# Attention of a two-block image network on one core: value sections at one place each, one normalisation an image, maxima five ahead, keys loaded from GpSimd's queue

## The chip, the cores and the metric

The kernel runs on one core of a Trainium2 chip. The time is device microseconds (us) from launch to end, the median of several runs; one more execution is taken by the hardware profiler, and its trace is what is read below. The engines have programs of their own and meet at semaphores: TensorE (PE; its weight loads PEld), VectorE (DVE), ScalarE (ACT), GpSimd (POOL) and SP, which here only issues DMAs.

## The reference

Sixteen images of 16 x 16 pixels and 192 channels pass a gated convolution, a quantised feed-forward layer, self-attention with 12 heads of 16 channels and relative positions, and a mixture of one shared and three routed experts. The change lies in the attention:

```python
attn_bias = (rel_h[:, :, :, :, None] + rel_w[:, :, :, None, :]).reshape(b * nH, hw, hw)
attn = jnp.einsum('bqd,bkd->bqk', q, k) * scale + attn_bias
attn = jax.nn.softmax(attn, axis=-1)
out = jnp.einsum('bqk,bkd->bqd', attn, v)
...
return out @ proj_w + proj_b
```

## The kernel before

The stages follow each other: convolution, feed-forward, the inputs of the attention (four rounds of four images, in which queries, keys, values and position terms are made and written to a DRAM tensor `qk_rows`), the attention, and the experts (MoE). The order within a stage is written out by hand: every engine has a `step` for an image, with twelve places, one for a head, and the table `WHEN` says at which place the other work of an image stands.

At place i of image b TensorE makes the scores of head i (`score`, from a ring of three banks) and, `AHEAD` heads ahead, the product whose row maxima the softmax needs (`maximum`, two banks). With `AHEAD` 4 the maxima of image b+1 end at place 7, and those of image b+2 begin at place 8, which is where the operands of image b+2 must have come. The maxima are transposed (`maxima_rows`, L1765), negated on ScalarE (`negate`), and their row is loaded by SP into the queries' tile `qa` (`load_maxima`); score 0 of the next image waits for it. Around this stand, each at its place:

- `values`: probabilities times values for four heads, as one section in two halves (kt 0 and 1), four matmuls on float32 data each. The sections are `values0`, `values1` of image b and `values2` of image b-1. ScalarE empties them (`evacuate`).
- `out_tokens` transposes the result back to tokens (two calls), VectorE divides by the sum of the softmax (`norm`, once for each call), `out_channels` transposes again, `out_T` (ScalarE) and `out_low` (VectorE) split it into a high and a low float16 part, and `project` multiplies; VectorE adds the result to x (`residual`).

`qa` (queries) and `ka` (keys) have three slots. SP loads the operands of image b+2 at the start of image b: six DMAs for the queries and their position terms, four for the keys (`load_operands`, all on L410). For images 0 to 2 it does so between the rounds of the inputs stage; the maxima of image 0 and the first of image 1 are made during the last round (`first_maximum`). GpSimd adds the projection's bias to x (`add_proj_b`), copies the values of an image into `Vb` (`copy_values`) and splits two pieces of the experts' weights an image (`split_piece`, `load_piece`), with DMAs of its own queue. SP also writes the position terms of a round to `qk_rows`, in 32 DMAs; the source lies where the probabilities will, so exponential 10 of image 0 waits for the last of these.

Of the kernel before, what the change touches and what calls it, by code (L numbers as in the profile page):

```python
# [5 lines left out]
ALU = mybir.AluOpType  # L6
# [6 lines left out]
P = 128  # L13
# [16 lines left out]
QB = 4  # L30
# [101 lines left out]
def build(nc, a, out, qk_rows):  # L132
    ctx = ExitStack()
    with ctx:
# [3 lines left out]
        def sem(name):  # L138
            return ctx.enter_context(nc.semaphore(name))
# [200 lines left out]
        rel_in, late_in = sem("rel_loaded"), sem("late_weights_loaded")  # L340
        stage_in = [sem(f"stage_loaded{i}") for i in range(STAGES)]
        qkv_hi, qkv_ready = sem("qkv_high_ready"), sem("qkv_weights_ready")
# [14 lines left out]
        g_share, g_gate, g_own = sem("g_share"), sem("g_gate"), sem("g_own")  # L357
        g_wsum, g_mixb, m_eff = sem("g_wsum"), sem("g_mixb"), sem("m_eff")
        bias_steps, bias_ready = sem("bias_steps"), sem("bias_rows_ready")
        m_bd = [[sem(f"m_bd{g}{part}") for part in range(2)] for g in range(2)]  # L360
# [12 lines left out]

        operands = [sem(f"operands_loaded{i}") for i in range(RING)]
        m_filled, m_drained, s_filled, s_drained = sem("max_filled"), sem("max_drained"), sem("score_filled"), sem("score_drained")
# [20 lines left out]
        def parts(name, n, k, half):  # L396
# [7 lines left out]
            return wgu[:, 2 * k, cols], wgu[:, 2 * k + 1, cols], MI  # L404


        @block.sync
        def _(sp):
# [46 lines left out]

            load(stage[:, 0, :], a["qkv"][0:P, :], stage_in[0])
            load(stage[0:REST, 1, :], a["qkv"][P:C, :], stage_in[1])
            load(stage[REST:P, 1, :], a["qkv"][P:C, :], stage_in[1])

# [27 lines left out]

            def load_operands(b, o):

                def heads(buf, row, kinds, first):  # L490

                    for m in range(first // TH, (first + HEADS - 1) // TH + 1):
                        begin, end = max(first, m * TH), min(first + HEADS, (m + 1) * TH)
                        load(buf[row * HD:(row + kinds) * HD, o, begin - first:end - first, :],
                             qk_rows[m, 0:kinds * HD, begin - m * TH:end - m * TH, bass.ds(b * PX, PX)], operands[o])

                heads(qa, 0, 1, 0)
                heads(qa, 1, 2, 0)
                for m in range((HEADS - 1) // TH + 1):
                    count = min(HEADS - m * TH, TH)  # L500
                    load(qa[KROWS:QROWS, o, m * TH:m * TH + count, :],
                         rel_rows(m)[0:count, :, :, bass.ds(b * PX, PX)].rearrange("h k c x -> (k c) h x"), operands[o])
                heads(ka, 0, 2, HEADS)
                heads(ka, 2, 1, HEADS)

# [7 lines left out]
            for b in range(RING - 1):  # L513
                load_operands(b, b)

            for it in range(RING - 1, B // QB):
                write_inputs(it, it == B // QB - 1)
                if it == RING - 1:
                    load_operands(RING - 1, RING - 1)

            def step(b, o, ahead):
                if ahead > 1 and not (isinstance(b, int) and b == 0):
                    sp.wait_ge(s_filled, b * HEADS)
                    load_operands(b + 2, (o + 2) % RING)
# [28 lines left out]
        def _(gp):  # L553
# [54 lines left out]
            gp.wait_ge(bias_steps, 4)  # L608
            gp.tensor_copy(bias_rows[0:1, :], bias_hi[0:1, :]).then_inc(bias_ready, 1)
            gp.wait_ge(bias_ready, 1)  # L610
            gp.tensor_copy(bias_rows[32:33, :], bias_mid[32:33, :]).then_inc(bias_ready, 1)
            gp.wait_ge(bias_ready, 2)
            gp.tensor_tensor(bias_rows[64:65, :], bias_rest[64:65, :], bias_mid[64:65, :], ALU.subtract).then_inc(bias_ready, 1)
            gp.wait_ge(bias_ready, 3)

# [162 lines left out]
        def _(dve):  # L778
# [131 lines left out]
            for g in range(2):  # L910
                for part, taps in enumerate(TAP_PARTS):
                    for e in range(EXPERTS):
                        w, ws = weff[:, g, taps, :], weffe[:, e, taps, :]
                        if e == 0:
                            dve.tensor_scalar(w, ws, gw[:, 0, g:g + 1], None, ALU.mult).then_inc(m_eff, 1)
                        else:
                            dve.wait_ge(m_eff, EXPERTS * (2 * g + part) + e)
                            dve.scalar_tensor_tensor(w, ws, gw[:, e, g:g + 1], w, ALU.mult, ALU.add).then_inc(m_eff, 1)

                    dve.wait_ge(m_eff, EXPERTS * (2 * g + part + 1))  # L920
                    for b in range(GB // 2):
                        last = dve.tensor_scalar(wbd[:, g, taps, b, :], weff[:, g, taps, :], mask[:, b:b + 1], None, ALU.mult)
                    last.then_inc(m_bd[g][part], 1)
                if g == 0:
                    dve.wait_ge(g_wsum, 1)
                    dve.tensor_scalar(mixb[:, :], gsum[:, :], convl_b[:, 0:1], None, ALU.mult).then_inc(g_mixb, 1)

# [194 lines left out]

            def norm(b, qt):

                dve.wait_ge(t_filled[qt], 2 * b + 1)
                o = t_bank[qt][:, 0:3 * P].rearrange("p (h d) -> p h d", d=2 * HD)
                dve.reciprocal(oinv[:, qt, :], o[:, :, HD]).then_inc(o_inv, 1)
                dve.wait_ge(o_inv, 2 * b + qt + 1)
                dve.tensor_tensor(on[:, qt, :, :], o[:, :, 0:HD], oinv[:, qt, :].unsqueeze(2).broadcast_to([P, HEADS, HD]),
                                  ALU.mult).then_inc(t_drained[qt], 1)  # L1130

# [31 lines left out]
            def step(b, o, tail, ahead):  # L1163
                for i in range(HEADS):
# [3 lines left out]
                    elif ahead > 1:  # L1168
                        maximum(b + 2, (o + 2) % RING, i - HEADS + AHEAD)
                    if tail and i in WHEN["out_tokens"]:  # L1170
                        norm(b - 1, WHEN["out_tokens"].index(i))
                    if tail and i == WHEN["out_low"]:
# [71 lines left out]
            def moe(n, u, before, following):  # L1244
                for j in range((1 + ROUTED) * MT):
# [7 lines left out]
                    if not before:  # L1253

                        if j == 0:
                            norm(B - 1, 0)
                            norm(B - 1, 1)
                        if j == 1:
# [28 lines left out]
        def _(act):  # L1287
# [21 lines left out]
            def qkv_highs():  # L1309

                for k in range(2):
                    act.wait_ge(stage_in[k], 16 * (1 + k))
                    act.activation(wqkv[:, 2 * k, :], stage[:, k, :], ACT.Copy).then_inc(qkv_hi, 1)
# [45 lines left out]
            for g in range(2):  # L1359
                for part, taps in enumerate(TAP_PARTS):  # L1360
                    if g == part == 1:
                        act.wait_ge(g_mixb, 1)
                        mixed(0)
# [190 lines left out]
        def _(pe):  # L1554
# [72 lines left out]
            def conv2(b):  # L1627
                pe.wait_ge(c_mixT, b // GB + 1)
                if b == 0:
                    pe.wait_ge(w2_ready, 1)  # L1630
                    pe.wait_ge(bias_ready, 3)
                past(pe, c_res, b - 2)
# [215 lines left out]
            def out_tokens(b, qt, n):  # L1848

                pe.wait_ge(z_drained, n)  # L1850
                if not (isinstance(b, int) and b == 0):
                    pe.wait_ge(t_drained[qt], (3 - qt) * b)
                for g in range(3):
# [3 lines left out]
            def out_channels(b):  # L1857
                pe.wait_ge(t_drained[0], 3 * b + 1)
                pe.wait_ge(t_drained[1], 2 * b + 1)
                for first, rows, x0 in ((0, P, 0), (TH, REST, PX)):  # L1860
# [90 lines left out]
            def moe(n, u, before, following):  # L1951
                for j in range((1 + ROUTED) * MT):
# [24 lines left out]
                    if not before:  # L1977
# [9 lines left out]
                        if j == 3:  # L1987
                            pe.wait_ge(t_drained[1], 2 * B)
                    if e and m == 1:
# [68 lines left out]
```

## Time and profile before

| | us |
|---|---|
| median of three runs | 797.8 (794.31 to 799.03) |
| profiled execution | 794.54 |
| its span, first to last instruction | 792.7 |
| TensorE busy in the span | 736.9 (93%) |
| VectorE, ScalarE, GpSimd busy | 513.1, 450.2, 280.2 |

The profile counts an engine as busy while an instruction of its own runs; a matmul's end is modelled, so starts are the safer thing to read. A line number in it is that of the program text; a helper's line stands for all its callers. Times in the rows are from the start of the span.

### The profile page before, as it was taken

How to read it: one execution, taken by the hardware profiler on the slowest of the kernel's cores; microseconds unless marked ns; L12 is line 12 of the kernel's file. 1: busy time of each engine (PE TensorE's matmuls, PEld its weight loads, DVE VectorE, ACT ScalarE, POOL GpSimd, SP SyncE). 2: the span in 40 equal slices, each digit the busy share in tenths (PEclk: the TensorE clock that was granted, in tenths of full speed). 3: DMA queues.
4: the chain of work that ended last, by engine and by line, in shares of the span. 5: the costliest groups of instructions: out<-in, count | busy, mean ns of one | idle time of the engine just before them, and what ended most of it. 6: DMA issues, size and time to landing. Idle time of an engine off the chain costs nothing.

```text
span 792.7 us, 17524 instructions
## 1 busy us (share of the span) xinstructions
PE 736.9 (93%) x6082; PEld 483.8 (61%) x6083; DVE 513.1 (65%) x1286; ACT 450.2 (57%) x805; POOL 280.2 (35%) x388
## 2 busy tenths in 40 slices
PE   7998676899999989999999999999999999999997
PEld 4786354587787745555555546666665666565665
DVE  6889699856548567888888755545545454545443
ACT  5774799646433466677677663535354444444452
POOL 6437256200261234433321013343434333334332
PEclk8999799988779699999999999999999999999999
DMA  8400000066676754444434000000000000000000
GB/s 241 111 2 1 0 1 0 1 184 159 109 210 167 172 125 111 127 109 103 118 102 92 9 2 1 21 1 21 1 6 15 0 20 0 20 0 20 0 21 21
DMA packets 60996, 48.04 MB, mean 61 GB/s; under 512 B 8136, under 2 KB 51976, under 8 KB 60940
## 3 DMA queue, kind: packets, MB, share of 16 engines
q1 hardware_dynamic: 59124, 43.10, 21.6%
q0 software_dynamic: 1824, 4.33, 2.0%
q8 instruction: 27, 0.44, 0.2%
q14 instruction: 21, 0.16, 0.1%
HBM read 28.40 MB, written 17.83 MB: 58 GB/s over the span
## 4 chain that ended last, share of the span: by engine, by line
PE 67%; DVE 11%; DMA 5%; ACT 5%; SPq 5%; issue 5%; POOL 1%; DVEq 0%; ACTq 0%; POOLq 0%
PE S L1722 14%; PE Z L1722 13%; PE S L1929 11%; PE S L1803 7%; SPq L410 5%; PE Z L1843 4%; PE T L1748 3%; PE S L1831 2%; DMA qa<-negm 2%; DMA ka<-qk_rows 2%; DVE xn L1159 2%; PE S L1619 2%; PE Z L1574 1%; PE Z L1831 1%; PE S L1854 1%
## 5 line engine op out<-in xcount | busy, mean ns | idle before, releaser
L765 POOL TENSOR_TENSOR hl<-hf,hh 128x512 f16<-128x512 f32 x96 | 111.0, 1156 | 216.1 <-ACT hh L1536 216.1
L1048 DVE TENSOR_REDUCE mx<-T 128x2 f32<-128x512 f32 x192 | 128.2, 688 | 33.0 <-PE T L1748 31.8
L1722 PE MATMUL S<-T,wgu 128*128 128x512 f16 x480 | 111.5, 379 | 0.0
L1722 PE MATMUL Z<-T,wgu 128*128 128x512 f16 x480 | 111.4, 379 | 0.0
L1536 ACT ACTIVATE hh<-hf 128x512 f16<-128x512 f32 x96 | 60.5, 630 | 80.8 <-DVE hf L1250 80.8
L1929 PE MATMUL S<-wdown,hh 128*128 128x192 f16 x744 | 86.7, 246 | 0.0
L1250 DVE TENSOR_TENSOR hf<-Z,sg 128x512 f32<-128x512 f32 x48 | 33.0, 687 | 76.5 <-ACT sg L1532 65.2
L1499 ACT ACTIVATE prob<-S 128x512 f32<-128x512 f32 x128 | 71.1, 591 | 19.9 <-PE S L1831 16.8
L1748 PE MATMUL T<-ka,qa 112*128 112x256 f16 x384 | 75.5, 278 | 5.7 <-DMA ka<-qk_rows 3.8
L1722 PEld LDWEIGHTS S<-T,wgu 128*128 128x128 f16 x480 | 46.4, 98 | 53.4 <-DVE hf L1250 1.7
L1722 PEld LDWEIGHTS Z<-T,wgu 128*128 128x128 f16 x480 | 46.1, 98 | 49.2
L1929 PEld LDWEIGHTS S<-wdown,hh 128*128 128x128 f16 x744 | 64.2, 98 | 7.3
L1532 ACT ACTIVATE sg<-Z 128x512 f32<-128x512 f32 x48 | 28.5, 594 | 69.7 <-PE Z L1722 69.7
L1250 DVE TENSOR_TENSOR hf<-S,sg 128x512 f32<-128x512 f32 x48 | 33.1, 689 | 53.4 <-ACT sg L1532 53.3
L1843 PE MATMUL Z<-prob,Vb 128*17 128x256 f32 x768 | 59.9, 385 | 0.4 <-ACT negm L1439 0.4
L1803 PE MATMUL S<-qk,wrel 128*128 128x64 f16 x768 | 58.6, 245 | 0.0
L1803 PEld LDWEIGHTS S<-qk,wrel 128*128 128x128 f16 x768 | 57.2, 110 | 0.4
L1831 PE MATMUL S<-qa,ka 124*128 124x256 f16 x256 | 49.7, 278 | 3.9 <-DMA qa<-negm 1.8
L1929 PE MATMUL S<-wdown,hl 128*128 128x192 f16 x372 | 51.0, 246 | 0.0
L1241 DVE SCALAR_TENSOR_TENSOR x<-S,comb,x 128x192 f32 (+1 forms) x92 | 34.1, 413 | 20.7 <-PE S L1929 20.5
L1748 PEld LDWEIGHTS T<-ka,qa 112*128 112x128 f16 x384 | 35.2, 99 | 17.8 <-DVE mx L1048 7.1
L1499 ACT ACTIVATE prob<-Z 128x512 f32<-128x512 f32 x64 | 38.1, 595 | 12.4 <-PE Z L1831 10.8
(269 smaller groups left out, 1296.0 us busy)
## 6 DMA issues: line engine op xcount, KB each, us to landing
qk_rows<-rel SPq DMA_DIRECT2D x128, 64.0 KB, 2.0
qk_rows<-qk SPq DMA_DIRECT2D x12, 512.0 KB, 4.8
qa<-qk_rows SPq DMA_DIRECT2D x32, 128.0 KB, 3.0
qa<-qk_rows SPq DMA_DIRECT2D x16, 256.0 KB, 3.7
x<-in_x SPq DMA_DIRECT2D x8, 384.0 KB, 4.8
out<-x SPq DMA_DIRECT2D x7, 384.0 KB, 2.6
qa<-qk_rows SPq DMA_DIRECT2D x32, 64.0 KB, 2.6
ka<-qk_rows SPq DMA_DIRECT2D x32, 64.0 KB, 3.1
```

The source lines that it names most:

```text
L410: sp.dma_start(dst, src).then_inc(s, 16)
L765: gp.tensor_tensor(hl[:, e % 2, m, :], hf[:, m, :], hh[:, e % 2, m, :], ALU.subtract).then_inc(h_lo, 1)
L1048: dve.tensor_reduce(mx[:, o, :, h], m_ring[h % 2].rearrange("p (t k) -> p t k", t=2), AX.X, ALU.max).then_inc(m_drained, 1)
L1250: dve.tensor_tensor(hf[:, m, :], g_ring[j % 2][1], sg[:, j % 2, :], ALU.mult).then_inc(g_drained, 1)
L1499: act.activation(prob[:, i, :], s_ring[i % 3], ACT.Exp, scale=HD ** -0.5).then_inc(s_drained, 1)
L1536: act.activation(hh[:, e % 2, m, :], hf[:, m, :], ACT.Copy).then_inc(h_hi, 1)
L1722: last = pe.matmul(dst, lhsT, rhs, start=(n == 0), stop=(n == len(parts) - 1))
L1748: last = pe.matmul(m_ring[h % 2][:, qt * PX:(qt + 1) * PX], qa[0:QROWS, o, h, qt * P:(qt + 1) * P], ka[0:QROWS, o, h, :], start=True, stop ...
L1803: last = pe.matmul(blk, wrel[:, w, d, r, :], qv[k], start=(n == 0), stop=(n == 2))
L1831: last = pe.matmul(s_ring[h % 3][:, kt * PX:(kt + 1) * PX], ka[0:SROWS, o, h, kt * P:(kt + 1) * P], qa[0:SROWS, o, h, :], start=True, stop ...
L1843: last = pe.matmul(z_bank[h % 4 * 2 * HD:h % 4 * 2 * HD + HD + 1, 0:PX], Vb[:, o, kt, h, :], prob[:, h, kt * PX:(kt + 1) * PX], start=(kt ...
L1929: last = pe.matmul(d_bank[half][:, t * C:(t + 1) * C], h[:, e % 2, m, tok], wdown[:, w, e, m, :], start=(k == m == 0), stop=(k == 2 and m ...
```

## The change

`AHEAD` goes from 4 to 5. In `WHEN` each section of values is at one place instead of two neighbouring ones (1, 5 and 9), the token transposes, the maxima's rows and the low part are a place earlier. `norm` waits for both token transposes and does one reciprocal and one product for 24 head columns instead of two for 12. SP loads the queries alone, and GpSimd loads the keys: those of images 0 to 2 behind `add_proj_b`, later ones ahead of `copy_values` and the weight pieces. Some semaphores of earlier stages are merged into one.

```diff
-AHEAD = HEADS // 3
+AHEAD = 5
...
-WHEN = {"values2": (1, 2), "out_tokens": (4, 5), "values0": (5, 6), "out_channels": 7, "out_low": 9, "maxima_rows": 8,
-        "project": (11, 11), "values1": (10, 11)}
+WHEN = {"values2": (1, 1), "out_tokens": (3, 4), "values0": (5, 5), "out_channels": 7, "out_low": 8, "maxima_rows": 7,
+        "project": (11, 11), "values1": (9, 9)}
...
+        def load_heads(engine, buf, b, o, row, kinds, first, done):
+
+            for m in range(first // TH, (first + HEADS - 1) // TH + 1):
+                begin, end = max(first, m * TH), min(first + HEADS, (m + 1) * TH)
+                engine.dma_start(buf[row * HD:(row + kinds) * HD, o, begin - first:end - first, :],
+                                 qk_rows[m, 0:kinds * HD, begin - m * TH:end - m * TH, bass.ds(b * PX, PX)]).then_inc(done[o], 16)
...
-            def load_operands(b, o):
...
-                heads(qa, 0, 1, 0)
-                heads(qa, 1, 2, 0)
+            def load_queries(b, o):
+
+                load_heads(sp, qa, b, o, 0, 1, 0, queries)
+                load_heads(sp, qa, b, o, 1, 2, 0, queries)
...
-                heads(ka, 0, 2, HEADS)
-                heads(ka, 2, 1, HEADS)
...
+            def load_keys(b, o):
+
+                load_heads(gp, ka, b, o, 0, 2, HEADS, keys)
+                load_heads(gp, ka, b, o, 2, 1, HEADS, keys)
+
+            gp.wait_ge(qk_out, QK_OUT)
+            for b in range(RING):
+                load_keys(b, b)
             gp.wait_ge(w_hi, 2)
...
             for b in range(RING, B):
+                gp.wait_ge(s_filled, (b - 2) * HEADS)
+                if b == RING:
+                    gp.wait_ge(qk_out, QK_OUT * (B // QB))
+                load_keys(b, b % RING)
+                copy_values(b, b % RING)
                 for i in range(done, min(done + PIECES_AN_IMAGE, len(LATE_PIECES))):
...
-                copy_values(b, b % RING)
...
+            def norm(b):
+
+                for qt in range(2):
+                    dve.wait_ge(t_filled[qt], 2 * b + 1)
+                o = S[0][:, :].rearrange("p (t x) -> p t x", t=2)[:, :, 0:3 * P].rearrange("p t (h d) -> p t h d", d=2 * HD)
+                dve.reciprocal(oinv[:, :, :], o[:, :, :, HD]).then_inc(o_inv, 1)
...
-                    pe.wait_ge(operands[o], (third + 1) * (16 * 10))
+                    pe.wait_ge(queries[o], (third + 1) * (16 * 6))
+                    pe.wait_ge(keys[o], (third + 1) * (16 * 4))
```

Where the instructions stand now. First TensorE at places 0 to 2 of an image, before: a score writes S1 or Z from `qa` and `ka`, a maximum writes T0 or T1, and values write Z from `prob` and `Vb`.

```order
L1831 MATMUL S1<-qa_118,ka_119 128x256 x2
L1748 MATMUL T0<-ka_119,qa_118 128x256 x2
L1831 MATMUL S1<-qa_118,ka_119 128x256 x2
L1748 MATMUL T1<-ka_119,qa_118 128x256 x2
L1843 MATMUL Z<-prob_124,Vb_117 17x256 x4
L1831 MATMUL Z<-qa_118,ka_119 128x256 x2
L1748 MATMUL T0<-ka_119,qa_118 128x256 x2
L1843 MATMUL Z<-prob_124,Vb_117 17x256 x4
```

The same places of TensorE in the changed program:

```order
L1842 MATMUL S1<-qa_118,ka_119 128x256 x2
L1759 MATMUL T1<-ka_119,qa_118 128x256 x2
L1842 MATMUL S1<-qa_118,ka_119 128x256 x2
L1759 MATMUL T0<-ka_119,qa_118 128x256 x2
L1854 MATMUL Z<-prob_124,Vb_117 17x256 x8
L1842 MATMUL Z<-qa_118,ka_119 128x256 x2
```

The two halves of the section are one run of eight now, and no score or maximum stands between them.

Second, TensorE from place 7 on, before: `on` is the normalised result that `out_channels` transposes, `mx` holds the maxima that `maxima_rows` transposes into Z.

```order
L1863 MATMUL S0<-ident,on_127 128x128 x2
L1863 MATMUL S0<-ident,on_127 64x128 x2
L1831 MATMUL Z<-qa_118,ka_119 128x256 x2
L1748 MATMUL T0<-ka_119,qa_118 128x256 x2
L1765 MATMUL Z<-ident,mx_120 12x128 x2
```

The same stretch in the changed program, up to the values of place 9:

```order
L1873 MATMUL S0<-ident,on_127 128x128 x2
L1873 MATMUL S0<-ident,on_127 64x128 x2
L1776 MATMUL Z<-ident,mx_120 12x128 x2
L1842 MATMUL Z<-qa_118,ka_119 128x256 x2
L1759 MATMUL T1<-ka_119,qa_118 128x256 x2
L1842 MATMUL S1<-qa_118,ka_119 128x256 x2
L1759 MATMUL T0<-ka_119,qa_118 128x256 x2
L1854 MATMUL Z<-prob_124,Vb_117 17x256 x8
```

The maxima's transposes stand right behind those of `out_channels`, ahead of the score and the maximum of place 8.

Third, GpSimd behind the bias additions, before: the low part of the projection's weights, then the values of image 0.

```order
L697 ISA
L697 TENSOR_TENSOR x<-x,proj_b 128x768
L701 REGISTER_ALU
L701 COMPARE_AND_BRANCH
L705 TENSOR_TENSOR wproj<-projs_99,wproj 128x2x192 [waits rel_proj_high]
L713 TENSOR_TENSOR carry_g<-negone 128x1 [waits in_drained]
```

The same place of GpSimd in the changed program:

```order
L695 ISA
L695 TENSOR_TENSOR x<-x,proj_b 128x768
L699 REGISTER_ALU
L699 COMPARE_AND_BRANCH
L411 DMA ka_119<-qk_rows 32x4x256 [waits qk_written]
L411 DMA ka_119<-qk_rows 32x8x256
L411 DMA ka_119<-qk_rows 16x4x256
L411 DMA ka_119<-qk_rows 16x8x256
```

Between the bias additions and the projection's weights there are now the key loads of images 0, 1 and 2, four DMAs each.

## Rows read from the trace of the kernel before

**Rows 1.** Images 1 to 14, busy us: PE, PEld, DVE, ACT, POOL; clock, DMA.

```profile
279.00:451.00 172.00, 165.10 (x1648) 95.58 (x1648) 138.85 (x267) 119.96 (x256) 54.35 (x103) 1.00 0.41 102
```

**Rows 2.** Timeline of TensorE: start, length, line, operation; idle before, and releaser.

```profile
279.16 0.39 PE L1831 MATMUL S<-qa,ka 124*128 124x256 f16 x2 [1.75 <-ACT prob L1499]
...
378.64 0.39 PE L1831 MATMUL S<-qa,ka 124*128 124x256 f16 x2
...
379.09 0.38 PE L1831 MATMUL S<-qa,ka 124*128 124x256 f16 x2
379.31 0.38 PE L1748 MATMUL T<-ka,qa 112*128 112x256 f16 x2
379.62 0.63 PE L1843 MATMUL Z<-prob,Vb 128*17 128x256 f32 x8
380.18 0.39 PE L1831 MATMUL Z<-qa,ka 124*128 124x256 f16 x2
...
386.54 0.38 PE L1765 MATMUL Z<-ident,mx 128*12 128x128 f32 x2
...
390.64 0.39 PE L1831 MATMUL S<-qa,ka 124*128 124x256 f16 x2 [0.17 <-DMA qa<-negm]
...
450.56 0.61 PE L1831 MATMUL S<-qa,ka 124*128 124x256 f16 x4 [0.53 <-DMA qa<-negm]
...
463.22 1.06 PE L1843 MATMUL Z<-prob,Vb 128*17 128x256 f32 x16
464.21 0.65 PE L1722 MATMUL T<-wroute,T 128*128 128x3 f16 x20
```

**Rows 3.** Waits from image 1 on: us in total, times, longest.

```profile
PEld S L1871 <- DVE o L1136: 4.0, 14, 0.7
PE T L1748 <- DMA ka<-qk_rows: 3.8, 5, 1.7
```

**Rows 4.** Timeline of ScalarE: image 0, and one clean image.

```profile
278.45 0.60 ACT L1499 ACTIVATE prob<-S 128x512 f32<-128x512 f32 x1 [2.70 <-DMA qk_rows<-rel]
...
387.18 0.36 ACT L1439 ACTIVATE negm<-Z 12x256 f16<-12x256 f32 x1
```

**Rows 5.** Timeline of SP's queue in the same image.

```profile
377.10 4.15 SPq L410 DMA_DIRECT2D qa<-qk_rows  x6
381.43 2.58 SPq L410 DMA_DIRECT2D ka<-qk_rows  x4
387.56 0.87 SPq L410 DMA_DIRECT2D qa<-negm  x1
```

**Rows 6.** Timeline of VectorE: one normalisation of two.

```profile
383.14 0.22 DVE L1127 RECIPROCAL oinv<-S 128x12 f32<-128x12 f32 x1
383.39 0.36 DVE L1129 TENSOR_TENSOR on<-S,oinv 128x192 f32<-128x192 f32 x1
```

**Rows 7.** DMA issues of the run: count, KB each, median us to landing.

```profile
qa<-qk_rows SPq DMA_DIRECT2D x32, 128.0 KB, 3.0
qa<-qk_rows SPq DMA_DIRECT2D x16, 256.0 KB, 3.7
...
ka<-qk_rows SPq DMA_DIRECT2D x32, 64.0 KB, 3.1
...
late_stage<-in_gu POOLq DMA_DIRECT2D x16, 96.0 KB, 2.4
```

**Rows 8.** GpSimd's own DMA issues in the attention stage: busy us, mean ns.

```profile
L725 POOL DMA_DIRECT2D late_stage<-in_down x8 | 5.3, 657 | 2.4 <-POOL wdown L743 1.8 <-POOL wroute L743 0.6
...
L733 POOL DMA_DIRECT2D late_stage<-in_gu x8 | 4.3, 536 | 2.4 <-POOL wgu L743 2.4
```

**Rows 9.** Timeline of GpSimd: the last addition of the projection's bias.

```profile
230.51 1.81 POOL L697 TENSOR_TENSOR x<-x,proj_b 128x768 f32 x1
```

**Rows 10.** Weight loads of TensorE at the first maximum of image 0.

```profile
235.65 0.15 PEld L1748 LDWEIGHTS T<-ka,qa 112*128 112x128 f16 x1 [0.28 <-issue]
```

**Rows 11.** Landing of GpSimd's weight pieces (late_stage).

```profile
DMA to landing us min/median/max: 1.8/2.6/4.5
```

More of the change, by code:

```diff
@@ L340, in build @@
         rel_in, late_in = sem("rel_loaded"), sem("late_weights_loaded")
-        stage_in = [sem(f"stage_loaded{i}") for i in range(STAGES)]
+        qkv_in = sem("qkv_loaded")
         qkv_hi, qkv_ready = sem("qkv_high_ready"), sem("qkv_weights_ready")
@@ L372, in build @@
         qk_out, rel_out = sem("qk_written"), [sem(f"rel_written{d}") for d in range(2)]
-        operands = [sem(f"operands_loaded{i}") for i in range(RING)]
+        queries, keys = [sem(f"queries_loaded{i}") for i in range(RING)], [sem(f"keys_loaded{i}") for i in range(RING)]
         m_filled, m_drained, s_filled, s_drained = sem("max_filled"), sem("max_drained"), sem("score_filled"), sem("score_drained")
@@ L454, in _ @@
             load(projs[REST:P, 1, :], a["proj_w"][P:C, :], late_in)
-            load(stage[:, 0, :], a["qkv"][0:P, :], stage_in[0])
-            load(stage[0:REST, 1, :], a["qkv"][P:C, :], stage_in[1])
-            load(stage[REST:P, 1, :], a["qkv"][P:C, :], stage_in[1])
+            load(stage[:, 0, :], a["qkv"][0:P, :], qkv_in)
+            load(stage[0:REST, 1, :], a["qkv"][P:C, :], qkv_in)
+            load(stage[REST:P, 1, :], a["qkv"][P:C, :], qkv_in)
             sp.wait_ge(f_res, FFN_DONE)
@@ L486, in write_inputs @@
                                  rel[h * HD:(h + 1) * HD, d, :, m, :], rel_out[d])
-            def load_operands(b, o):
[L490 to L495, printed above, removed]
-                heads(qa, 0, 1, 0)
-                heads(qa, 1, 2, 0)
+            def load_queries(b, o):
+                load_heads(sp, qa, b, o, 0, 1, 0, queries)
+                load_heads(sp, qa, b, o, 1, 2, 0, queries)
                 for m in range((HEADS - 1) // TH + 1):
@@ L501, in load_operands @@
                     load(qa[KROWS:QROWS, o, m * TH:m * TH + count, :],
-                         rel_rows(m)[0:count, :, :, bass.ds(b * PX, PX)].rearrange("h k c x -> (k c) h x"), operands[o])
-                heads(ka, 0, 2, HEADS)
-                heads(ka, 2, 1, HEADS)
+                         rel_rows(m)[0:count, :, :, bass.ds(b * PX, PX)].rearrange("h k c x -> (k c) h x"), queries[o])
             def load_maxima(b, o):
@@ L513, in _ @@
             for b in range(RING - 1):
-                load_operands(b, b)
+                load_queries(b, b)
             for it in range(RING - 1, B // QB):
@@ L608, in _ @@
             gp.wait_ge(bias_steps, 4)
[L609 to L614, printed above, removed]
+            gp.tensor_copy(bias_rows[0:1, :], bias_hi[0:1, :]).then_inc(bias_steps, 1)
+            gp.wait_ge(bias_steps, 5)
+            gp.tensor_copy(bias_rows[32:33, :], bias_mid[32:33, :]).then_inc(bias_steps, 1)
+            gp.wait_ge(bias_steps, 6)
+            gp.tensor_tensor(bias_rows[64:65, :], bias_rest[64:65, :], bias_mid[64:65, :], ALU.subtract).then_inc(bias_steps, 1)
+            gp.wait_ge(bias_steps, 7)
             def output_bias():
@@ L1169, in step @@
                         maximum(b + 2, (o + 2) % RING, i - HEADS + AHEAD)
-                    if tail and i in WHEN["out_tokens"]:
-                        norm(b - 1, WHEN["out_tokens"].index(i))
+                    if tail and i == WHEN["out_tokens"][1]:
+                        norm(b - 1)
                     if tail and i == WHEN["out_low"]:
@@ L1361, in _ @@
                     if g == part == 1:
-                        act.wait_ge(g_mixb, 1)
+                        act.wait_ge(g_wsum, 2)
                         mixed(0)
```

32 lines of the change are left out of this document (13 added, 19 removed).

## The prediction

> **What bounds the kernel now.** I first read the busy time by stage, to see which stage the change touches and which engine fills it. The attention stage of images 1 to 14 is 172 us of the span, and TensorE is busy for 165 of them at a full granted clock, with VectorE at 139, ScalarE at 120 and GpSimd at 54 [rows 1]. A gain there must come out of TensorE's own program, or out of the 7 us in which it stands. Next I took TensorE's timeline for one image that nothing disturbs. It runs from score 0 at 378.64 to the next score 0 at 390.64, so 12.0 us; a score and a maximum together take 0.45 (378.64 to 379.09), of which the score is 0.22 (379.09 to 379.31) and the maximum as much [rows 2]. Image 1 starts at 279.16 and image 15 at 450.56: 171.4 us for 14 images, 12.24 each [rows 2]. So 14 x 0.24 = 3.4 us are not in the clean step. The list of waits says what they are, 3.8 us for the keys' load in five places, and it shows a wait of the clean step as well: in the weight loads, 4.0 us in 14 places for VectorE's low part ahead of the projection [rows 3].
>
> A second loop runs beside TensorE's. The transposed maxima (L1765) start at 386.54, ScalarE negates them at 387.18 to 387.54, SP issues their row at 387.56, and score 0 of the next image starts at 390.64 after a wait of 0.17 for just that row [rows 2, 4, 5]. From score 0 it is 7.90 to the transposes, 0.64 + 0.36 on ScalarE and 3.10 for the row: 12.0 again. TensorE's order and this loop are equally long, so a change that shortens one alone gains nothing.
>
> **Values in one place.** Each of the three sections is now eight matmuls on end instead of two times four. Apart, a half begins 0.09 after the maximum before it could hand over (379.31 + 0.22 = 379.53, start 379.62) and occupies 0.56 until the next score (380.18), so two cost 1.30 [rows 2]. The trace has one such pair on end, at the start of the MoE stage: 463.22 to 464.21, so 0.99 and with the entry 1.08 [rows 2]. I take 0.22 for each of three merges, 0.66 an image; the bounds are 0 (the pair only drains later) and 0.66.
>
> **Maxima five ahead, rows at place 7, low part at 8.** The maxima keep their number. The transposes of the rows move up by one place (0.45) and have two merged sections ahead of them (0.44): 7.90 - 0.89 = 7.01. On ScalarE they now stand straight behind the two copies of out_T instead of behind another exponential. With 0.36 for the copy and the same 0.64 ahead of it, the negation ends at 8.01, and with 3.10 for the row the loop closes at 11.1. TensorE's own order is 12.0 - 0.66 for the merges - 0.17 for the row's wait - 0.29 for the projection's (4.0 / 14), since the low part is a place earlier: 10.9. What comes new is VectorE. Its low part, two operations of some 0.4, now stands between the reductions of places 8 and 9 and starts when the reduction of place 8 is done, some 8.5 after score 0; the reduction of place 9 (0.6) so ends at about 9.95, and its bank is wanted again at place 11, which TensorE reaches at about 9.85. I bound that wait by 0 and 0.25. So the loop of the rows ends last, at 11.1, with TensorE at 10.9 to 11.15 close behind it, and I take **11.2** an image. Ends: 11.0 and 11.6 (half of the merges lost).
>
> **One normalisation.** Two reciprocals of 0.22 and two products of 0.36 [rows 6] become one of each over twice the elements. It saves at most two starts, about 0.3 us of VectorE an image. VectorE is busy for 81% of the stage [rows 1], and its result is wanted at place 7, three places later. I cost it at nothing: the cover is the 0.45 of places 5 and 6 and the values between; without it the saving is still 0.3 at most.
>
> **Keys from GpSimd's queue.** SP issues six query DMAs in 4.15 us and then four key DMAs in 2.58 [rows 5]. That ends at 384.01, 6.9 after the first query; the last of the four starts 0.6 before and lands 3.1 later [rows 7], about 9.4 after the start, which is why place 8 waits for it. Both queues now start on the same count of finished scores. The queries' last issue starts 3.5 after the first and lands 3.0 to 3.7 later [rows 7]: 6.5 to 7.2. The four key DMAs are GpSimd issues of 0.54 to 0.66 [rows 8] and land after 2.4 (96 KB from this queue) to 3.1 (64 KB of keys from SP's) [rows 7], so by 5.3. The first maximum that needs them is at place 7 now: seven places of 0.45, two sections of 1.08, two token transposes of 0.33 and a score are 6.2 after score 0, and the load, which began 1.54 ahead of score 0 (377.10 to 378.64), begins 0.65 less ahead, since half a section has left the end of the step: 0.9, so 7.1 in all. That just covers it, so the keys' 3.8 us go; what is next late is the queries, by 0 to 0.1. On GpSimd the waiting instruction has the copy of the values and two weight pieces behind it, which are wanted an image later at the earliest; TensorE and the maxima wait for the loads alone.
> So 14 images: 171.4 - 14 x 11.2 = **-14.6** (ends -17.4 and -9.0). The last image has no maxima and gets the merges alone, partly under its exponentials: **-0.4** (0 to -0.66).
>
> A rule that speaks against this move is on the Trainium skill's page SBUF — State Buffer, section "SBUF: two separate sides": while VectorE holds the shared port pair in a two-port mode, GpSimd can't write the descriptors of a DMA of its own queue. Here GpSimd's issues last 0.54 and 0.66 in the mean with VectorE busy for 81% of the stage [rows 1, 8], so the trace does not agree so far; by the rule the second rival below would come.
>
> **The first keys.** Images 0 to 2 used to be loaded by SP long before they are needed. Now they stand behind the last projection bias on GpSimd, which ends at 230.51 + 1.81 = 232.32 [rows 9]. The first maximum loads its weights at 235.65 [rows 10], so 3.3 us later. Start 0.2, three issues of 0.6, a landing of 2.9 (between the 2.4 and 3.1 above) [rows 7, 8]: 237.2, so TensorE stands 1.6. Ends: 0.1 with three issues of 0.54 and the shortest landing of GpSimd's queue, 1.8 [rows 11], and 3.3 with 0.66 and its longest, 4.5 [rows 11], since the DMA engines are busy with SP's writes there. It lies on the path: from this unit on everything follows TensorE, down to SP's 32 writes of the position rows, whose end holds exponential 10 of image 0 for 2.70 until 278.45 [rows 4], and with it the start of image 1. That wait is the reason why image 0 itself gains nothing. **+1.6.**
> By the fit on the Trainium skill's page DMA: Bandwidth & Descriptors, section "Anatomy of one DMA — SWDGE (gpsimd) path" (2.0 us and a part for the bytes), the last 64 KB would take 2.15 and the wait would be about 0.85, an estimate that would lower the sum by 0.75; the trace's 2.4 for 96 KB lies 0.2 above that fit.
>
> The merged semaphores, and the weights' one wait for both halves, are in stages before, on counters that are long full: nothing.
>
> **Sum.** 794.54 for the profiled execution - 14.6 - 0.4 + 1.6 = 781.1. The median of the runs, 797.8, stands 3.3 above that execution, so I forecast 784.4, rounded 784.5, 1.7% faster.
>
> **Rivals.** 1. The time freed on TensorE comes back as waits for VectorE and ScalarE: empty places now follow each other at 0.45, while a reduction and an exponential take 0.5 to 0.6 each. The loops' near equality speaks for it, the ring of three scores and two maxima and the 19% that VectorE is free against it. A step of 11.75: -6.9 - 0.1 + 1.6, so 792.4.
> 2. The keys come late in every image. It decides from a landing of 8.1 us after the start on (7.1 + 13.4 / 14). If VectorE's work holds up GpSimd's issues to 2.0 each, three times rows 8, the keys land at 0.2 + 6.0 + 2.9 = 9.1; place 7 waits 2.0, the step is 13.2, and 14 x 0.96 + 1.6 - 0.4 = +14.6: 812.4, slower than before. For it: GpSimd has weight pieces and their DMAs between; against it the issue times above.
> 3. The change doesn't do what it says: a section on end costs as much as two halves. Step 11.6, -9.0 + 1.6 = 790.4. Against it the one pair in the trace, which is followed by another kind of matmul than here.
>
> **Chances.** Forecast 0.66 (779 to 789 by the ends of step and first wait), rival 1 0.18, rival 3 0.09, rival 2 0.07. The range of 8 in 10 goes from 777 to 794: a step of 11.0 with a short first wait gives 780, and the runs scatter by some 3 (794.31 to 797.8); the high end takes in rivals 1 and 3, the former with a first wait at its longest. A measurement tells some 1% from no change, 789.8 here: faster 0.72 (the forecast but for its upper edge, and the lower parts of rivals 1 and 3), within 1% 0.21, slower 0.07.
>
> **What would show it.** The values' group on TensorE with starts 0.99 apart for sixteen records; score 0 of successive images 11.2 apart; no wait for the keys in the loop, but one of 1 to 2 us for them at the very first maximum, on GpSimd's DMAs issued from 232.4 on; image 1 starting 1.6 later than 279.16. The forecast is wrong if place 7 waits for queries or keys, if waits of TensorE for the reductions exceed 0.3 an image, or if the row of the maxima still ends the step at 11.5 or more.

## The result, and the profile after

The changed kernel takes 800.12 us (median of 20 runs, 798.0 to 807.43), the kernel before 793.99 in the same comparison (20 runs): a ratio of 1.0077, 95% interval 1.0056 to 1.0098. It is 0.8% slower, where 1.7% faster was forecast, and lies outside the range of 777 to 794. The profiled execution took 798.63 (span 796.8), against 794.54 before.

First the attention stage as a whole, images 1 to 14 as in [rows 1]:

```profile
279.00:451.00 172.00, 154.43 (x1644) 102.37 (x1645) 133.48 (x235) 115.85 (x253) 87.00 (x162) 1.00 0.62 104
```

TensorE has 10.7 us less work than in [rows 1], but the stage is as long, so the work that left came back as idle time. The DMA engines are busy for 0.62 of it instead of 0.41, at the same GB/s. The timeline of TensorE answers to [rows 2]; one image, and the ends of the stage:

```profile
140.92 0.60 PE L1721 MATMUL T<-ident,xn 128*128 128x128 f32 x4
235.50 0.58 PE L1759 MATMUL T<-ka,qa 112*128 112x256 f16 x2 [1.34 <-DMA ka<-qk_rows]
279.58 0.39 PE L1842 MATMUL S<-qa,ka 124*128 124x256 f16 x2 [1.76 <-DMA qa<-negm]
391.23 0.39 PE L1842 MATMUL S<-qa,ka 124*128 124x256 f16 x2
392.21 1.06 PE L1854 MATMUL Z<-prob,Vb 128*17 128x256 f32 x16
393.20 0.39 PE L1842 MATMUL Z<-qa,ka 124*128 124x256 f16 x2
398.67 0.39 PE L1759 MATMUL T<-ka,qa 112*128 112x256 f16 x2 [1.12 <-DMA qa<-qk_rows]
399.33 0.38 PE L1776 MATMUL Z<-ident,mx 128*12 128x128 f32 x2
403.54 0.39 PE L1842 MATMUL S<-qa,ka 124*128 124x256 f16 x2
450.85 0.61 PE L1842 MATMUL S<-qa,ka 124*128 124x256 f16 x4 [0.43 <-DMA qa<-negm]
464.08 0.65 PE L1732 MATMUL T<-wroute,T 128*128 128x3 f16 x20
```

From score 0 to score 0 it is 12.31 (391.23 to 403.54). The first maximum of place 7 waits 1.12 for the queries, and the transposes of the maxima, which stand behind it, start 8.10 after score 0, not 7.01. From image 1 to image 15 it is 171.27 (279.58 to 450.85), where [rows 2] has 171.40. The list of waits shows the same in thirteen of the images, in place of the keys of [rows 3]:

```profile
PE T L1759 <- DMA qa<-qk_rows: 15.2, 13, 1.5
```

The queues in that image (SP's own, and GpSimd's issues), for [rows 5, 8]:

```profile
390.27 2.63 SPq L411 DMA_DIRECT2D qa<-qk_rows  x4
390.37 2.19 POOL L411 DMA_DIRECT2D ka<-qk_rows  x4 [5.64 <-PE Z L1842]
393.08 1.40 SPq L417 DMA_DIRECT2D qa<-qk_rows  x2
400.46 0.88 SPq L417 DMA_DIRECT2D qa<-negm  x1
```

The landings, for [rows 7] (count, KB each, median us from issue):

```profile
qa<-qk_rows SPq DMA_DIRECT2D x32, 128.0 KB, 4.6
qa<-qk_rows SPq DMA_DIRECT2D x16, 256.0 KB, 4.9
ka<-qk_rows POOLq DMA_DIRECT2D x32, 64.0 KB, 3.3
```

The two queues start 0.1 apart, and the queries land in 4.6 and 4.9 instead of 3.0 and 3.7. The last of six, one of 128 KB, is issued 3.5 after the first (393.08 + 0.70 - 390.27), so by these medians the load is complete 8.1 after its start; the matmul that waits for it begins 8.4 after it (398.67).

The end of the program is a second place. Each engine's queue closes with a drain (line 134, which opens and closes the program's block; duration min/median/max in ns, then its start). Two rows of the kernel before that were not shown above:

```profile
L134 POOLq DRAIN  x1: 4138/4138/4138, 787.3 to 787.3; - x1
L134 SPq DRAIN  x1: 7/7/7, 792.5 to 792.5; - x1
```

And of the changed kernel:

```profile
L134 POOLq DRAIN  x1: 9371/9371/9371, 787.2 to 787.2; - x1
L134 SPq DRAIN  x1: 13/13/13, 792.3 to 792.3; - x1
```

SP's queue, which waits for the last stores, comes to its end at the same time in both. GpSimd's drain began at the same time too, but it ended at 791.4 before, ahead of SP, and at 796.6 now: 4.3 behind it, with nothing left to do.

So the balance of the profiled executions, each from its own start of the inputs stage (140.92 here; 142.57 in the kernel before, whose row is this), is as follows.

```profile
142.57 0.60 PE L1711 MATMUL T<-ident,xn 128*128 128x128 f32 x4
```

Image 1 starts 138.66 after it instead of 136.59: +2.1. The fourteen images: -0.1. From image 15 to the first routing matmul 13.23 instead of 13.65: -0.4. The end: +4.2. Together +5.8, and the medians differ by 6.1. So close a match is partly chance. The stages ahead of the inputs are left out (they were 1.65 shorter here, and the two profiled executions differ by 4.1), as they end anywhere from 139.2 to 146.1 in versions that have them alike; and a version below with the same attention program took 174.4 for the fourteen images in its profile, not 171.3.

### The profile page after: what moved, and what is told of

Its sections match the earlier page's. It is cut to its first block, busy times and chain, and to the rows that moved or that the text cites. A ratio compares the mean times of both kernels' runs of the same rounds, so it can differ in the third digit from the quotient of the medians.

```text
span 796.8 us, 17442 instructions
## 1 busy us (share of the span) xinstructions
PE 727.7 (91%) x6083; PEld 491.4 (62%) x6083; DVE 508.5 (64%) x1254; ACT 446.1 (56%) x805; POOL 315.8 (40%) x452
## 3 DMA queue, kind: packets, MB, share of 16 engines
q0 software_dynamic: 4128, 9.05, 5.0%
## 4 chain that ended last, share of the span: by engine, by line
PE 56%; DVE 12%; DMA 10%; SPq 8%; issue 5%; ACT 4%; POOL 3%; DVEq 0%; POOLq 0%; ACTq 0%
PE S L1732 13%; PE Z L1732 13%; PE S L1939 11%; DMA qa<-qk_rows 8%; PE S L1814 5%; SPq L411 4%; SPq L417 4%; PE Z L1854 2%; PE T L1759 2%; DVE xn L1170 2%; POOL x L695 2%; PE S L1629 2%; PE S L1842 1%; DVE hqa L966 1%; ACT hid L1405 1%
## 5 line engine op out<-in xcount | busy, mean ns | idle before, releaser
L1058 DVE TENSOR_REDUCE mx<-T 128x2 f32<-128x512 f32 x192 | 126.0, 688 | 35.4 <-PE T L1759 34.9
L1759 PE MATMUL T<-ka,qa 112*128 112x256 f16 x384 | 76.4, 281 | 17.9 <-DMA qa<-qk_rows 15.2
L411 POOL DMA_DIRECT2D ka<-qk_rows x64 | 35.4, 559 | 54.5 <-PE Z L1842 54.5
L1854 PE MATMUL Z<-prob,Vb 128*17 128x256 f32 x768 | 50.8, 382 | 0.3 <-ACT negm L1449 0.2
```

Source lines behind the costliest of these rows:

```text
L411: engine.dma_start(buf[row * HD:(row + kinds) * HD, o, begin - first:end - first, :], qk_rows[m, 0:kinds * HD, begin - m * TH:end - m * TH ...
L1058: dve.tensor_reduce(mx[:, o, :, h], m_ring[h % 2].rearrange("p (t k) -> p t k", t=2), AX.X, ALU.max).then_inc(m_drained, 1)
L1759: last = pe.matmul(m_ring[h % 2][:, qt * PX:(qt + 1) * PX], qa[0:QROWS, o, h, qt * P:(qt + 1) * P], ka[0:QROWS, o, h, :], start=True, stop ...
L1854: last = pe.matmul(z_bank[h % 4 * 2 * HD:h % 4 * 2 * HD + HD + 1, 0:PX], Vb[:, o, kt, h, :], prob[:, h, kt * PX:(kt + 1) * PX], start=(kt ...
```

## The experiments

The theory: keys issued at the same time on a second queue lengthen the queries' landing, that puts a wait at place 7 which gives back all that the table gained, and GpSimd's drain is longer. Rivals: the queries are only wanted earlier and land as ever; GpSimd's queue itself is what slows them; or the end is all that was lost. Ratios are to the kernel before, with 95% intervals; a difference from the changed kernel is one of ratios (1.0077) times 794.

**Keys back on SP's queue, table kept.**

```diff
             def load_queries(b, o):
...
+                load_heads(sp, ka, b, o, 0, 2, HEADS, keys)
+                load_heads(sp, ka, b, o, 2, 1, HEADS, keys)
```

> The changed kernel with the keys back on SP's queue, behind the six query DMAs; the table stays. Theory (keys issued at the same time on a second queue slow the queries' landing, and these hold place 7): the query DMAs land in 3.0 and 3.7 us again, not 4.6 and 4.9, and their wait at place 7 goes; but the keys, the last four of ten on one queue, land 9.4 after the start of the load, so 8.5 after score 0 where place 7 is reached at 6.2: a wait of 2.3 for keys, a step of 13.3 instead of 12.28, +14 over fourteen images; the end falls by 4.2 since GpSimd has 35 DMAs again, and the first keys are in time (-0.4): 810 against 800 of the changed kernel, 2% above before. Rival (the load merely begins later against place 7, landings unchanged by the second queue): queries land in 4.6 and 4.9 here too and the keys even later, at 10.5 or more, so a step of 14.4 and 825.

Measured: 822.38, ratio 1.0335 (1.0298 to 1.0371). Landings:

```profile
qa<-qk_rows SPq DMA_DIRECT2D x32, 128.0 KB, 3.0
qa<-qk_rows SPq DMA_DIRECT2D x16, 256.0 KB, 3.6
```

The queries are fast again on the same table, so the rival that they land as ever is out. The keys' wait is longer than expected (2.8 in the mean of eleven, not 2.3), and it costs more than its length. First the timeline around one such wait, then two stretches (busy us of PE, PEld, DVE, ACT, POOL; granted clock; DMA).

```profile
403.17 0.38 PE L1832 MATMUL S<-qa,ka 124*128 124x256 f16 x2
406.90 0.61 PE L1749 MATMUL T<-ka,qa 112*128 112x256 f16 x2 [3.35 <-DMA ka<-qk_rows]
408.58 0.63 PE L1832 MATMUL Z<-qa,ka 124*128 124x256 f16 x2
```

```profile
300.00:360.00 60.00, 49.66 (x436) 31.97 (x437) 35.58 (x62) 31.04 (x66) 16.30 (x30) 0.80 0.32 81
360.00:400.00 40.00, 33.36 (x357) 22.10 (x355) 29.28 (x52) 24.84 (x55) 15.23 (x28) 1.00 0.40 100
```

Behind a stand of 3.35 a score's pair lasts 0.63 instead of 0.38: TensorE runs at its lower level (1.2 GHz) for a while, and the granted clock of 300 to 360, with waits of 2.6 to 3.7, is 0.80. From 360 to 400, where the waits were 1.7 to 2.4, it stayed at 1.00. The longer waits and this, which the theory had not counted, put the time 12 above its 810.

**Keys on GpSimd, old table.**

```diff
-AHEAD = 5
+AHEAD = HEADS // 3
...
-WHEN = {"values2": (1, 1), ...
+WHEN = {"values2": (1, 2), ...
```

> The changed kernel with the old place table and maxima four ahead: keys on GpSimd's queue and the single normalisation alone. Theory: the load begins 1.54 ahead of score 0 and the queries land 8.35 after its start, 6.8 after score 0, where place 8 is reached after 7.4 or later: no wait in the loop, the old key waits (3.4) go, first keys +0.4, GpSimd's closing drain +4.2: +1.2 against before, 795.2. Rival (the loss lies in the end alone): the same loop, also 795. Rival (key issues disturb GpSimd, VectorE or the loads in every image, whatever the table): a step over 12.24 and more than 800.

Measured: 799.44, ratio 1.0072 (1.0041 to 1.0103), 4.9 above the kernel before in the same comparison, where +1.2 was expected. In the profile it is 0.8 more from the start of the inputs stage to the MoE, and the drain lasts 9371 ns (+4.2). Queries landed in 4.5 and 4.8, yet place 8 did not wait for them:

```profile
391.32 0.39 PE L1842 MATMUL S<-qa,ka 124*128 124x256 f16 x2 [0.17 <-DMA qa<-negm]
403.33 0.39 PE L1842 MATMUL S<-qa,ka 124*128 124x256 f16 x2 [0.18 <-DMA qa<-negm]
```

The step is the old 12.01. Image 1 starts 2.5 later and the fourteen images take 1.8 less, where +0.4 and -3.4 were expected: both came out worse, by 3.7 together. On the old table the loop gains less than the first image loses, and the end is what remains.

**Half of the queries an image earlier.** The three DMAs of heads 0 to 7 of image b+3 are issued in image b, behind the maxima's row.

```diff
-                    load_queries(b + 2, (o + 2) % RING)
+                    load_queries(b + 2, (o + 2) % RING, (1,))
...
+                if early:
+                    sp.wait_ge(s_filled, b * HEADS + TH)
+                    load_queries(b + 3, o, (0,))
```

> The changed kernel, with the three query DMAs of heads 0 to 7 of an image issued an image earlier, behind the row of the maxima, so that only three remain at the usual time. Theory (the landing of the queries at place 7 is all that keeps the step at 12.28): no wait for queries at place 7, a step of 11.0 to 11.2, 14 x 1.2 = -16 against the changed kernel: 784, with the longer closing drain still in it. Rival (VectorE and ScalarE take over once the wait is gone): a step of 11.75, 793. Rival (only the end lost): no gain, 800.

Measured: 789.12, ratio 0.9921 (0.9895 to 0.9948), 12.4 below the changed kernel. No wait for queries is left in the list, and the timeline gives the step of the forecast:

```profile
389.09 0.39 PE L1848 MATMUL S<-qa,ka 124*128 124x256 f16 x2
396.04 0.38 PE L1782 MATMUL Z<-ident,mx 128*12 128x128 f32 x2
400.19 0.39 PE L1848 MATMUL S<-qa,ka 124*128 124x256 f16 x2
```

The transposes start 6.95 after score 0 and the step is 11.10. The other rivals are out: VectorE and ScalarE do not take over at 11.75, and the end is not all. From image 1 to image 15 it is 159.1, not 14 x 11.1 = 155.4: the first step is 13.4, and three later ones are 11.7, each with a wait of 0.42 to 0.48 for the row of the maxima at its end.

**The rows ahead of the waiting maximum.** One number: `AHEAD` 4 with the new table.

> The changed kernel with maxima four ahead, the rest of the table as changed: the transposes of the rows at place 7 stand ahead of the first maximum of image b+2, at place 8, that waits for queries. Theory (the wait for the queries passes in full into the next step because it stands ahead of the rows' transposes): the row goes out 1.0 earlier than in the changed kernel, less what the transposes now wait for VectorE's last maximum at place 7 (0.4 to 0.7); a wait for queries of 0.5 to 0.9 stays at place 8 but overlaps the row's flight. Step 11.4 to 11.6, -10 to -12 against the changed kernel: 789. Rival (the order of the two does not matter, the wait passes on either way): a step of 12.0 to 12.3, 797 to 800.

Measured: 795.77, ratio 1.0006 (0.9975 to 1.0037), 5.6 below the changed kernel, half of what was expected.

```profile
390.19 0.38 PE L1776 MATMUL Z<-ident,mx 128*12 128x128 f32 x2 [0.58 <-DVE mx L1058]
401.88 0.38 PE L1776 MATMUL Z<-ident,mx 128*12 128x128 f32 x2 [0.58 <-DVE mx L1058]
```

The queries land as late as in the changed kernel (4.6 and 5.0) and nobody waits for them; the rows now wait 0.58 for VectorE's last maximum and the step is 11.7. So the wait of place 7 did hold up the rows, as the theory has it. Which part the order of the two has in it is not shown: with `AHEAD` 4 the first maximum of image b+2 also stands a place later, and its queries were there. Image 1 started 2.3 later than in the changed kernel, counted from the inputs stage; why is open.

**The last low part on VectorE,** so that GpSimd ends earlier.

```diff
+                    if not following and j == (1 + ROUTED) * MT - 1:
+                        dve.wait_ge(h_hi, n * 12 + j + 1)
+                        dve.wait_ge(h_lo, n * 12 + j)
+                        dve.tensor_tensor(hl[:, e % 2, m, :], hf[:, m, :], hh[:, e % 2, m, :], ALU.subtract).then_inc(h_lo, 1)
```

> The changed kernel with the very last low part of the experts (one subtraction of 512 tokens, the last work of GpSimd) on VectorE, so that GpSimd's closing drain begins earlier; nothing else. Theory (the drain of 9.37 us behind GpSimd's last instruction ends the program, 4.2 behind the last store): GpSimd's last subtraction is then the one before, some 3.5 to 4 us earlier; the drain ends by 793 where the stores end at 792.3, and the time falls by 3.5 to 4.2 against the changed kernel, to about 796. Rival (the last stores end the program and the drain is only a record that waits for them): the drain's end stays 4 us behind the stores, or grows, and the time stays at 800.

Measured: 796.63, ratio 1.0031 (0.9999 to 1.0064), 3.7 below the changed kernel. The first routing matmul and the drains:

```profile
468.39 0.65 PE L1738 MATMUL T<-wroute,T 128*128 128x3 f16 x20
L134 POOLq DRAIN  x1: 9374/9374/9374, 786.4 to 786.4; - x1
L134 SPq DRAIN  x1: 13/13/13, 796.2 to 796.2; - x1
```

GpSimd's drain is as long but ends at 795.8, ahead of SP again, and from the first routing matmul to the end of the span (796.4) it is 328.0 instead of 332.7. The drain did end the changed program.

**What the drain goes by.** Two probes on the kernel before: more DMAs of GpSimd's queue in the feed-forward stage, into a tile that nobody reads (64 of 16 rows, or 18 of 128 rows). For a free semaphore, two of an earlier stage are merged as in the change.

```diff
+            for k in range(64):
+                r, c = k * 16 % P, k * 16 // P * 4
+                gp.dma_start(probe[r:r + 16, c:c + 4], a["ident"][r:r + 16, c:c + 4]).then_inc(probe_in, 16)
```

> The kernel before, with 64 more DMAs of GpSimd's queue in the feed-forward stage, each 16 rows of 16 bytes into a tile that nobody reads: 99 DMAs as in the changed kernel, but 1024 small packets more at most instead of 2304. The closing drain of GpSimd, 4.14 before and 9.37 changed: if it goes by the number of DMAs (82 ns each and 1.28), 9.4; if by the packets of that queue (2.27 ns each), 6.5.

> The kernel before, with 18 more DMAs of GpSimd's queue in the feed-forward stage, each 128 rows of 8 bytes into a tile that nobody reads: 53 DMAs, but up to 4128 packets as in the changed kernel. The closing drain of GpSimd: by the number of DMAs 5.6; by packets 9.4.

Measured, with 64 more and then with 18 more (the times, 812.7 and 794.33 of one run each, also hold the probes' issues and say nothing here); the last row of each is GpSimd's queue, with packets, MB and their share of the DMA engines:

```profile
L134 POOLq DRAIN  x1: 9363/9363/9363, 801.3 to 801.3; - x1
L134 SPq DRAIN  x1: 7/7/7, 806.5 to 806.5; - x1
q0 software_dynamic: 3872, 4.35, 2.0%
```

```profile
L134 POOLq DRAIN  x1: 5608/5608/5608, 786.7 to 786.7; - x1
q0 software_dynamic: 2400, 4.35, 2.0%
```

By the number of DMAs 9.4 and 5.6 were expected, and came. The figures for the packets, 6.5 and 9.4, took for granted packet counts that the probes did not make: against 1824 packets in the kernel before and 4128 in the changed one there were 3872 and 2400, and by these it would be 8.8 and 5.4. So the two probes part the two readings by 0.6 and 0.2 only, but the drains of 9.36 and 5.61 lie within 0.01 of the number's figures, and the changed kernel's 4128 packets and 9.05 MB took no longer than these 3872 and 4.35 MB: it is the number of DMAs. With 64 more, the old program too ended with the drain, 4.2 behind SP.

**Later keys from ScalarE.** The keys of images 0 to 2 on SP, later ones issued by ScalarE behind exponentials 0 and 1.

```diff
+                    if i < 2 and ahead > 1 and not (isinstance(b, int) and b == 0):
+                        load_heads(act, ka, b + 2, (o + 2) % RING, 2 * i, 2 - i, HEADS, keys)
```

> The changed kernel with the keys of images 0 to 2 on SP's queue as before, and those of later images issued by ScalarE behind exponentials 0 and 1 (two DMAs each), at nearly the same time as SP's queries; GpSimd issues no key load. Theory (two loads at the same time share the DMA engines, whoever issues): the queries land in 4.5 or more for 128 KB again, the wait at place 7 stays at 0.9 to 1.4, the step at 12.2 to 12.4 or a little more for ScalarE's issues; without the long drain and the first wait the time falls by 4.2 + 1 to about 795. Rival (GpSimd's software queue is what slows the queries): queries land in 3.0 and 3.7, the wait goes, step 11.1 to 11.5, and 780 to 785.

Measured: 790.11, ratio 0.9966 (0.9938 to 0.9995). Neither theory's numbers:

```profile
qa<-qk_rows SPq DMA_DIRECT2D x32, 128.0 KB, 3.7
qa<-qk_rows SPq DMA_DIRECT2D x16, 256.0 KB, 4.2
ka<-qk_rows ACTq DMA_DIRECT2D x26, 64.0 KB, 3.7
```

The queries are slowed by half as much. The wait at place 7 is all but gone, and the step is still 12.0: ScalarE now spends 2.1 us of an image on its four issues, and TensorE's token transposes wait for ScalarE's copies (7.5 us in 12 waits). That the one causes the other is not tested. ScalarE's first issue comes 1.6 after SP's, GpSimd's came 0.1 after, so this run does not tell the kind of queue from the moment of issue. The next one does.

**Keys on GpSimd, but behind the copy of the values.**

```diff
-                load_keys(b, b % RING)
                 copy_values(b, b % RING)
+                load_keys(b, b % RING)
```

> The changed kernel with GpSimd's key loads behind the copy of the values instead of ahead of it, so that they start some 3.5 us after SP's six query DMAs, not with them. Theory (two loads in flight at once lengthen each other): the first query DMAs land in 3.0 to 3.7 again and only the last ones overlap, median of the 128 KB ones 3.0 to 3.8; the wait at place 7 is then for the keys, which land at about 394.2 + 2.2 + 3.3 on the scale of the changed kernel's image (score 0 at 391.23), 8.5 after score 0 where 6.2 is wanted: 2.2, a step of 13.2. Rival (the queries are slow on this table whatever the keys do): 4.6 as before, and both late.

Measured, one run of 823.17:

```profile
qa<-qk_rows SPq DMA_DIRECT2D x32, 128.0 KB, 3.0
qa<-qk_rows SPq DMA_DIRECT2D x16, 256.0 KB, 3.7
ka<-qk_rows POOLq DMA_DIRECT2D x32, 64.0 KB, 3.7
```

The same DMAs on the same two queues, only not issued at the same time: the queries land in 3.0 and 3.7 as in [rows 7], and the keys are late by about 2. So it is the start at the same time, not GpSimd's queue as such, that costs the queries 1.2 to 1.6. The keys did not land faster for being apart (3.7, and 3.3 together). Whether another engine's keys, started at the very moment of the queries, would slow them as much, no run shows.

**Two versions from what was found.** The first joins the halves, the low part on VectorE and the keys of image 0 ahead of the bias additions.

> The changed kernel with half of the queries an image earlier, the keys of image 0 issued by GpSimd ahead of the projection's bias additions, and the last low part of the experts on VectorE: the three repairs together, the keys still on GpSimd. Theory: the step of 11.1 that the halves alone gave (789), no wait for the first keys (-1.1), no tail behind the stores (-3.7): 784. Rival (the first image is held by SP's writes of the position rows whatever TensorE does, so the first keys' wait is worth nothing): 785.5.

Measured: 782.62, ratio 0.9873 (0.9835 to 0.9910). Image 1 starts 1.4 earlier than with the halves alone, both counted from the inputs stage, where the first keys' wait was 1.05. One execution each does not show more than that: six kernels that load the first keys as the changed one does, itself among them, start image 1 from 138.7 to 141.0 after the start of the inputs stage, this version 137.8.

The second puts every load back on SP, in an order by need:

```diff
+                if 1 in halves:
+                    load_heads(sp, ka, b, o, 0, 2, HEADS, keys)
+                    load_heads(sp, ka, b, o, 2, 1, HEADS, keys)
+                for m in halves:
+                    done = (keys, queries)[m]
...
+                    pe.wait_ge(keys[o], (third + 1) * (16 * 7))
+                if h == TH:
+                    pe.wait_ge(queries[o], (third + 1) * (16 * 3))
```

> The changed kernel's table and single normalisation with all loads back on SP's queue, GpSimd issuing none: the keys of image b+2 and the queries of heads 8 to 11 at the start of image b, the queries of heads 0 to 7 of image b+3 behind the maxima's row of image b, each half waited for where it is first read. Theory (the table is worth 11.1 a step when no load is late; the keys on one queue, first at the start of the image, land 5.7 after the load's start, 4.8 after score 0, where 6.2 is wanted; the closing drain falls to 4.1 and hides behind the stores): 783 to 784, 1.3% below before. Rival (SP's ten loads and the row, 7.4 us of issues in 11.1, crowd each other and the row is late): step 11.6 to 12, 790 or more.

Measured: 779.04, ratio 0.9832 (0.9798 to 0.9865), faster than both kernels; 783 to 784 had been expected. The timeline and SP's queue in one image:

```profile
388.95 2.09 SPq L417 DMA_DIRECT2D qa<-qk_rows  x3
390.95 0.38 PE L1841 MATMUL S<-qa,ka 124*128 124x256 f16 x2
391.32 2.45 SPq L411 DMA_DIRECT2D ka<-qk_rows  x4
393.96 1.71 SPq L417 DMA_DIRECT2D qa<-qk_rows  x3
402.05 0.38 PE L1841 MATMUL S<-qa,ka 124*128 124x256 f16 x2
```

Ten loads on one queue, the step 11.10, and no wait for queries or keys. GpSimd's drain is 4140 ns again, hidden.

## Why the prediction was wrong

The step that failed is "The queries' last issue starts 3.5 after the first and lands 3.0 to 3.7 later [rows 7]: 6.5 to 7.2", with "what is next late is the queries, by 0 to 0.1" behind it. The 3.5 held; the landing was taken from a kernel in which no other load started beside the queries, and with the keys beside them it was 4.6 to 4.9. The next place of loss was named, but its 1.1 to 1.5 were put at 0 to 0.1. The text had its own measure: a landing 8.1 after the start makes the stage come out even, by the working of rival 2. The load came at 8.1 to 8.4, and the stage came out at -0.1; only it was the queries, not the keys. Rival 2's mechanism itself did not come: GpSimd issued four key DMAs in 2.19, 0.55 each, with VectorE busy for 78% of the stage.

The Trainium skill bears on this move, on the page DMA: Bandwidth & Descriptors, section "Issuing engines are not separate DMA queues": DMAs of all issuing engines run on the same 16 DMA engines and interleave, so that a second issuer saves only issue time. The trace agrees as to the saving: issue time on SP fell from 6.9 to 4.2. The price is this case's own number, 1.2 to 1.6 in the queries' landing.

The second miss is a term that the sum did not have, GpSimd's drain: +4.2. The row was in the trace of before, 1.1 ahead of SP's end; its price is that of 64 more DMAs. With it, the sum would have been -9.2 instead of -13.4; the halves, which repair the landing and keep the drain, came out at -6.3 (0.9921). The 3 between them are the fourteen images, 159.1 for 156.8, and image 1, 2.6 later for 1.6.

A third term was off without touching the mechanism: the 3.3 that the sum adds for the median, 797.8 of three runs. Over twenty runs the median is 793.99, 0.5 below the profiled execution. That the forecast and the drain together, 788.7, lie next to the 789.12 of the halves is therefore luck. Two ends were also added up wrongly: the lower end of the first keys' wait leaves out its start of 0.2, and the ends of step and first wait give 780 to 792, not 779 to 789. The measured time lies outside of either.

The other terms: merged values start 0.99 apart for sixteen records, as taken. The loop of the rows was put at 11.1 and TensorE close behind; with the landing repaired it is 11.10, with the transposes at 6.95 for 7.01 and no wait for the row in that step. The first keys were put at 1.6 and waited 1.34; five more kernels with the same first keys waited 1.05 to 2.23. By the fit on the Trainium skill's page DMA: Bandwidth & Descriptors, section "Anatomy of one DMA — SWDGE (gpsimd) path", it would have been 0.85, an estimate. The waits lie on both sides of the middle between the two figures, so these runs do not decide for one of them. Image 1 started 2.1 later; over the profiles, six kernels with the first keys on SP start it 135.9 to 137.2 after the start of the inputs stage, and six with them on GpSimd as here 138.7 to 141.0. The last image gave its 0.4. Rivals 1 and 3 did not come. Even the repaired versions do not give 14 x 11.2: 159.1 and 157.6 (the latter for all loads on SP) from image 1 to image 15, since a few steps are longer: three of the later ones in each wait for the row of the maxima.

## What to carry to other kernels

A landing time holds for the traffic it was measured in: here a load that was moved to a second queue, so that it started together with another, lengthened that other one's landing, and the one that was just in time was late. Before such a move, look which load is wanted first and issue it an image ahead, or order one queue by need, which with this table took the kernel from 0.8% slower to 1.7% faster than before. (The same order of loads with the old table was not run.) And count what an engine's queue has to close at the end: each DMA given to GpSimd had its price there, which shows once the drain outlasts the last store.

## What the runs showed of the hardware

- GpSimd's closing drain lasted 4.14 us with 35 DMAs of its queue, 5.61 with 53, 9.36 and 9.37 with 99: 82 ns for each, whether it moved 256 bytes or 128 KB.
- DMAs issued 0.1 us apart from two queues landed in 4.6 instead of 3.0 (128 KB), while the rate over the stage was the same (104 and 102 GB/s) and the DMA engines were busy for 0.62 instead of 0.41 of it. Issued apart, from the same queues, they landed in 3.0. The keys' 64 KB took 3.3 together and 3.7 apart.
- With the keys back on SP's queue, an image with a stand of 3.35 us had a granted clock of 0.80 and a step of 16.8, one with 2.79 had 0.89 and 15.2, and one with 2.50 kept 1.00 and took 13.7; without a stand, in the halves, the step was 11.1. So the two longer stands cost 4 to 6, and the shortest about its own length.
